# Masked attention: scores from float16 halves of scaled queries and keys

### What is the reference?

```python
def _L1_xattn_ref(queries, keys, values, mask, Wq, bq, Wk, bk, Wv, bv, Wo, bo):
    q = split_heads(queries @ Wq + bq)
    k = split_heads(keys @ Wk + bk)
    v = split_heads(values @ Wv + bv)
    scores = jnp.einsum('bhqd,bhkd->bhqk', q, k) / jnp.sqrt(jnp.float32(HD))
    scores = jnp.where(mask, jnp.float32(-1000000000000000.0), scores)
    attn = jax.nn.softmax(scores, axis=-1)
    ctx = jnp.einsum('bhqk,bhkd->bhqd', attn, v)
    ctx = ctx.transpose(0, 2, 1, 3).reshape(b, sq, d)
    return ctx @ Wo + bo
# in reference():
x = x + _L1_xattn_ref(_layernorm(x), ctx_1024, ctx_1024, mask, Wq, bq, Wk, bk, Wv, bv, Wo, bo)
```

### Which lines change?

Queries and keys are multiplied by powers of two and split into a float16 high half and a float16 low half. Scores are the sum of three float16 products: high x high, high x low and low x high. The powers come from upper bounds: peak magnitude of the weights, times 256, (for the keys times the context's peak), plus the peak of the bias. VectorE computes the peaks and bounds at the start of the layer, and TensorE spreads them over the partitions. ScalarE makes the high halves, VectorE the low halves. The weights and bias of the queries are loaded ahead of those of the values. Scaling back is folded into the factor `s_scale` at L3087.

```diff
-        k_blocks = sb("k_blocks", [P, DC, HPC, KEYS])
+        k16 = sb("k16", [P, 2, DC, KEYS], F16)
+        k_blocks = sb("k_blocks", [P, 2, DC, HPC, KEYS], F16)
+        q16 = sb("q16", [P, 2, DC, S], F16)
+        over = AcrossMax(core, ctx, "x_over", 5, 6, 7)
+        PARTS = ((0, 0), (0, 1), (1, 0))
-        KV_LOADS, LOADS = 1 + 2 + DC + 1, 2 + DC + 2
+        KV_LOADS, LOADS = 1 + 3 + 2 * DC + 1, 3
@@ sync
+                load_w(0, kv_loaded)
+                load_column(bq_col, b_q, kv_loaded)
                 load_w(2, kv_loaded)
...
-                load_w(0, loaded)
-                load_column(bq_col, b_q, loaded)
@@ tensor, after the context is turned
+                over.turn(pe, peak[:])
+                over.turn_back(pe)
@@ tensor
                 def scores(b, t):
+                    if t == 0:
+                        pe.wait_ge(q_split, 1)
+                        pe.sem_inc(q_split, -1)
                     for c in range(DC):
-                        last = nc.tensor.matmul(ps[:, SC + c, :], qT[:, c, t * P:(t + 1) * P],
-                                                k_blocks[:, c, :, bass.ds(b * SK, SK)], start=True, stop=True)
+                        for i, j in PARTS:
+                            last = nc.tensor.matmul(ps[:, SC + c, :], q16[:, i, c, t * P:(t + 1) * P],
+                                                    k_blocks[:, j, c, :, bass.ds(b * SK, SK)], start=(i == j == 0), stop=(i == 1))
@@ scalar
+                def queries_high():
+                    act.drain()
+                    nc.scalar.activation(q16[:, 0], qT[:], ACT.Copy, scale=up[:, 0:1].bitcast(F32)).then_inc(q_hi, 1)
...
                         if t == 1 and more:
                             queries_out(0)
                             queries_out(1)
+                            queries_high()
...
+                act.wait_ge(up_made, 1)
+                act.sem_inc(up_made, -1)
+                nc.scalar.activation(k16[:, 0], kT[:], ACT.Copy, scale=up[:, 1:2].bitcast(F32)).then_inc(k_hi, 1)
+                act.drain()
                 for c in range(DC):
                     for h in range(HPC):
-                        last = nc.scalar.activation(k_blocks[:, c, h, :], kT[:, c, :], ACT.Copy, scale=own_head[:, h:h + 1])
+                        last = nc.scalar.activation(k_blocks[:, 0, c, h, :], k16[:, 0, c, :], ACT.Copy, scale=own_head[:, h:h + 1])
@@ vector, start of the layer
+                dve.wait_ge(kv_loaded, 16 * KV_LOADS)
+                for i, src in enumerate((w[:, 0], w[:, 1], c_rows[:])):
+                    nc.vector.tensor_reduce(peak[:, i:i + 1], src, AX.XY, ALU.max, apply_absolute_value=True)
...
+                over.spread_out(dve)
+                over.wait(dve)
+                nc.vector.tensor_scalar(bound[:], over.all[:, 0:2], float(D), None, ALU.mult)
...
+                def queries_low():
+                    dve.wait_ge(q_hi, 1)
+                    dve.sem_inc(q_hi, -1)
+                    nc.vector.scalar_tensor_tensor(out=q16[:, 1], in0=qT[:], scalar=up_f[:, 0:1], in1=q16[:, 0],
+                                                   op0=ALU.mult, op1=ALU.subtract).then_inc(q_split, 1)
                 routes.add(dve, 0)
                 ahead.rows(dve, 0)
                 dve.drain().then_inc(rows_kept, 1)
-                dve.wait_ge(kv_loaded, 16 * KV_LOADS)
+                dve.wait_ge(k_hi, 1)
+                dve.sem_inc(k_hi, -1)
+                nc.vector.scalar_tensor_tensor(out=k16[:, 1], in0=kT[:], scalar=up_f[:, 1:2], in1=k16[:, 0],
+                                               op0=ALU.mult, op1=ALU.subtract)
...
+                for c in range(DC):
+                    for h in range(HPC):
+                        last = nc.vector.tensor_scalar(k_blocks[:, 1, c, h, :], k16[:, 1, c, :], own_head[:, h:h + 1], None, ALU.mult)
+                last.then_inc(lows_made, 1)
@@ vector, maximum
-                        scalar=HD ** -0.5, in1=low[:, bass.ds(b * TT + t, 1), :].broadcast_to([P, H, SK]),
+                        scalar=s_scale[:], in1=low[:, bass.ds(b * TT + t, 1), :].broadcast_to([P, H, SK]),
@@ vector, sequence
                     for t in range(TT):
+                        if t == 2 and more:
+                            queries_low()
                         if t + 2 < TT:
                             maximum(b, t + 2)
```

More of the change, by code:

```diff
@@ L2740, in masked_attention @@
         kT = sb("kT", [P, DC, KEYS])
-        k_blocks = sb("k_blocks", [P, DC, HPC, KEYS])
+        k16 = sb("k16", [P, 2, DC, KEYS], F16)
+        k_blocks = sb("k_blocks", [P, 2, DC, HPC, KEYS], F16)
+        q16 = sb("q16", [P, 2, DC, S], F16)
+        peak, bound = sb("peak", [P, 5]), sb("bound", [P, 2])
+        power, up, down = sb("power", [P, 2], I32), sb("up", [P, 2], I32), sb("down", [P, 2], I32)
+        s_scale = sb("s_scale", [P, 1])
         v_rows = sb("v_rows", [P, B, D])
@@ L2750, in masked_attention @@
         kv_loaded, loaded, made = lasting("kv_loaded"), lasting("loaded"), sem("made")
+        over = AcrossMax(core, ctx, "x_over", 5, 6, 7)
+        up_made, k_hi, k_split, lows_made, q_hi, q_split = (
+            sem(n) for n in ("up_made", "k_hi", "k_split", "lows_made", "q_hi", "q_split"))
+        PARTS = ((0, 0), (0, 1), (1, 0))
         pre_full, pre_out, blocks_made = sem("pre_full"), sem("pre_out"), sem("blocks_made")
@@ L2951, in _ @@
                 pe.sem_inc(blocks_made, -1)
+                pe.wait_ge(lows_made, 1)
+                pe.sem_inc(lows_made, -1)
                 pe.wait_ge(v_out, B // 2)
@@ L3052, in _ @@
                 nc.vector.memset(v_blocks[:], 1.0)
+                dve.wait_ge(kv_loaded, 16 * KV_LOADS)
+                for i, src in enumerate((w[:, 0], w[:, 1], c_rows[:])):
+                    nc.vector.tensor_reduce(peak[:, i:i + 1], src, AX.XY, ALU.max, apply_absolute_value=True)
+                for i, src in enumerate((bq_col, bk_col)):
+                    nc.vector.tensor_reduce(peak[:, 3 + i:4 + i], src[:], AX.X, ALU.max, apply_absolute_value=True)
+                dve.drain().then_inc(over.ready, 1)
+                over.spread_out(dve)
+                over.wait(dve)
+                nc.vector.tensor_scalar(bound[:], over.all[:, 0:2], float(D), None, ALU.mult)
+                dve.drain()
+                nc.vector.tensor_tensor(bound[:, 1:2], bound[:, 1:2], over.all[:, 2:3], ALU.mult)
+                dve.drain()
+                nc.vector.tensor_tensor(bound[:], bound[:], over.all[:, 3:5], ALU.add)
+                dve.drain()
+                nc.vector.tensor_scalar(bound[:], bound[:], 2.0 ** -100, None, ALU.max)
+                dve.drain()
+                nc.vector.tensor_scalar(power[:], bound[:].bitcast(I32), 23, None, ALU.arith_shift_right)
+                dve.drain()
+                nc.vector.tensor_scalar(up[:], power[:], -1.0, 2.0 * 127 + 14, ALU.mult, ALU.add)
+                nc.vector.tensor_scalar(down[:], power[:], -14.0, None, ALU.add)
+                dve.drain()
+                nc.vector.tensor_scalar(up[:], up[:], 23, None, ALU.logical_shift_left)
+                nc.vector.tensor_scalar(down[:], down[:], 23, None, ALU.logical_shift_left)
+                dve.drain().then_inc(up_made, 1)
+                up_f, down_f = up[:].bitcast(F32), down[:].bitcast(F32)
+                nc.vector.scalar_tensor_tensor(out=s_scale[:], in0=down_f[:, 0:1], scalar=HD ** -0.5, in1=down_f[:, 1:2],
+                                               op0=ALU.mult, op1=ALU.mult)
+                def queries_low():
[3 more added lines that the diff above has]
+                                                   op0=ALU.mult, op1=ALU.subtract).then_inc(q_split, 1)
                 routes.add(dve, 0)
```

### What did one profiled run look like?

The page is one execution under the profiler, slowest core; times in us unless marked ns, Lnnn a source line. Parts: engine busy times, 40 slices in busy tenths (PEclk is TensorE's granted clock), DMA queues, the critical chain, the costliest instruction groups (busy, mean ns, idle before and its releaser), DMA issues. The chain is left out here.

```text
span 1980.3 us, 40601 instructions
## 1 busy us (share of the span) xinstructions
PE 1592.1 (80%) x13654; PEld 1034.4 (52%) x13654; DVE 1476.3 (75%) x3122; ACT 1239.5 (63%) x2331; POOL 896.7 (45%) x884
## 2 busy tenths in 40 slices
PE   3889999999999999999669986033564689996777
PEld 1456666666666666665447774032333466665333
DVE  6987878788887888878565777685872787876865
ACT  2677777777777777777335785554784344444655
POOL 0546677677767767676400000065443555652000
PEclk9999999999999999999879998555676799996899
DMA  7222323232332323233032230353014111321001
GB/s 214 58 58 60 73 61 73 60 71 62 68 66 65 69 61 72 63 71 70 5 121 86 86 118 22 128 198 111 22 44 131 40 38 27 42 26 17 1 21 65
DMA packets 171125, 135.70 MB, mean 69 GB/s; under 512 B 82259, under 2 KB 153782, under 8 KB 170678
## 3 DMA queue, kind: packets, MB, share of 16 engines
q1 hardware_dynamic: 165558, 118.59, 22.9%
q0 software_dynamic: 5376, 14.69, 3.9%
HBM read 61.92 MB, written 12.58 MB: 38 GB/s over the span
## 5 line engine op out<-in xcount | busy, mean ns | idle before, releaser
L983 POOL TENSOR_TENSOR a_ops<-a_ident_down,a_top 64x256 f16<-64x256 f32 x256 | 255.4, 998 | 309.0 <-DVE a_top L765 298.9
L765 DVE TENSOR_REDUCE a_top<-ps 128x2 f32<-128x1024 f32 x256 | 312.2, 1219 | 106.9 <-DVEq L764 106.8
L620 ACT ACTIVATE a_p_hi<-ps 128x512 f16<-128x512 f32 x512 | 314.2, 614 | 78.3 <-ACTq L618 78.2
L621 ACT ACTIVATE a_probs<-ps 128x512 f32<-128x512 f32 x512 | 319.9, 625 | 0.0
L994 POOL TENSOR_TENSOR a_p_lo<-a_probs,a_p_hi 128x1024 f16<-128x1024 f32 x128 | 272.3, 2128 | 22.4 <-issue 9.1
L494 PE MATMUL ps<-a_ops 128*128 128x512 f16 x512 | 195.5, 382 | 19.0 <-PEq L489 17.4
L514 PE MATMUL ps<-a_v_hi,a_p_hi 128*128 128x65 f16 x2048 | 202.8, 196 | 3.2 <-PEq L507 3.2
L518 PE MATMUL ps<-a_v_hi,a_p_lo 128*128 128x65 f16 x2048 | 203.0, 195 | 0.0
L517 PE MATMUL ps<-a_v_lo,a_p_hi 128*128 128x64 f16 x2048 | 202.9, 194 | 0.0
L514 PEld LDWEIGHTS ps<-a_v_hi,a_p_hi 128*128 128x128 f16 x2048 | 189.8, 99 | 18.0 <-issue 4.2
L517 PEld LDWEIGHTS ps<-a_v_lo,a_p_hi 128*128 128x128 f16 x2048 | 189.0, 99 | 14.2 <-issue 0.6
(11 more groups left out here) (534 smaller groups left out, 3694.3 us busy)
## 6 DMA issues: line engine op xcount, KB each, us to landing
a_ops<-a_qk SPq DMA_DIRECT2D x384, 128.0 KB, 2.4
f_w<-in_L_ffn_W_dram SPq DMA_DIRECT2D x16, 1024.0 KB, 7.5
a_qd<-a_qk SPq DMA_DIRECT2D x128, 64.0 KB, 2.3
g_stage<-in_L_attn_gp_w_dram SPq DMA_DIRECT2D x8, 1024.0 KB, 6.5
X<-in_x_dram SPq DMA_DIRECT2D x8, 512.0 KB, 9.7
expert_rows<-gate_u SPq DMA_DIRECT2D x8, 512.0 KB, 3.0
g_stage<-in_L_attn_dp_w_dram SPq DMA_DIRECT2D x8, 512.0 KB, 7.7
expert_out<-e_c_out SPq DMA_DIRECT2D x8, 512.0 KB, 2.9
```

The source lines that it names most:

```text
L620: nc.scalar.activation(p_hi[:, h % 2, k, :], scores, ACT.Exp, bias=PROBS_UP, scale=score_scale)
L621: nc.scalar.activation(probs[:, h % 2, k, :], scores, ACT.Exp, bias=PROBS_UP, scale=score_scale).then_inc(powers_made, 1)
L765: nc.vector.tensor_reduce(top[:, c % 2, 2 * pair:2 * pair + 2], ps[:, ROW:ROW + 2, :], AX.X, ALU.max).then_inc(row_taken, 1)
L983: made = nc.gpsimd.tensor_tensor(ops[other, c % 2, i, B_Q, part * HALF:(part + 1) * HALF].rearrange("p (j q) -> p j q", q=HD), ident_down[ ...
```

### What were the times without the change?

| what | us |
|---|---|
| median of three timed executions | 1979.9 |
| lowest and highest of them | 1979.26, 1983.19 |
| profiled execution, its own time | 1982.08 |
| span of the core in that execution | 1980.3 |
| TensorE busy in the span | 1592.1 (80%) |
| VectorE busy | 1476.3 (75%) |
| ScalarE busy | 1239.5 (63%) |
| GpSimd busy | 896.7 (45%) |
| first score product of the layer starts at | 1549.4 |
| last score product of the layer starts at | 1792.4 |

### Faster or slower?

New time over old: 1.0208, so slower.

The changed kernel takes 2020.4 us (median of four; 2018.86 to 2023.37) where the kernel before takes 1980.15 us on the same runs. The ratio is 1.0208, with a 95% interval of 1.0196 to 1.0220: 40 us slower, clear of the noise. The profiled execution took 2018.86 us, with a span of 2017.1 us.

What follows compares the result with a forecast made beforehand. TensorE has little idle time in the loop, but the order of VectorE's work was taken to decide when the next scores start. 1979.9 + 20 (loop) + 7 (opening) = about 2007 us, between 1991 and 2021.

Steps and rivals of the forecast that it cites:

- A gain of 1 us a sequence from cheaper products: Where TensorE sets the pace, two or three tiles of a sequence, scores fall from 1.72 to 1.30 us: about 1 us.
- The wait behind the gathered rows: Next sequence's first tile: scores wait for low query halves VectorE makes after the gathered adds; its scaling comes 2.7 us later.
- The lower clock: TensorE's values and projection, queued behind the first scores, slip 3.5 to 4 us, partly at lower clock after idling.
- 2.8 us a sequence, 20 us in all: In the loop: net loss per sequence after subtracting the gain from cheaper products, seven times, 20 us.
- 7 us for the opening: Ahead of the loop: VectorE's weight reductions, scales and 16 low key blocks, ScalarE's blocks 4 us later; adds 7 us.
- The way to the other side: Low halves ready in time: all 32 tiles gain 0.43 us (14 us), opening costs 7, ending near 1973 us; faster 6%.

### Why was the prediction wrong in size?

The main cause of the 40 us is the place of the low halves in VectorE's program. TensorE's first scores of each next sequence waited 3.3 to 4.3 us for them, because VectorE first added the gathered rows (2.0 to 2.4 us) and took statistics; in five of the seven, TensorE then ran at half clock in the scores behind the wait or in the tile behind them. With the low halves made ahead of the gathered rows, and no other edit, the kernel took 1996.1 instead of 2020.4 us: 24.3 us belong to the place.

With no halves made in the loop and float16 products kept it took 1993.07 us, 3.0 us less. That difference understates the work of making the halves: a typical sequence took 32.37 us with them well placed and 31.22 us without, 8 us over seven sequences, but the kernel without them lost 4.8 us in two tiles at half clock that the other did not have. The 13.1 us that are left against the kernel before (1979.94 us) are not the opening of the layer alone. In that kernel's trace the opening grew by 7.1 us and the loop by 5.8 us: 1.9 us because each of 32 scalings takes 1.28 instead of 1.22 us with its factor in memory, and the two tiles at half clock.

The prediction was 2007 us, within 1991 to 2021 us. The direction and the main mechanism held, and the median of 2020.4 us lies at the range's very edge. Its price for a sequence of the loop, 2.8 us net, was too low: it was 4.8 us. Point by point:

- **A gain of 1 us a sequence from cheaper products** was subtracted. This step fails outright. With no waits in the loop the kernel with three float16 products took 1993.07 us and the one with two float32 products 1991.9 us: no gain that can be measured. TensorE was busy 91% of the loop, but from the last tile of a sequence into the next VectorE's rows followed each other without a gap, and TensorE only waited 2.66 instead of 2.16 us for its outputs. Where VectorE did wait for TensorE, in tile 1, it came 0.4 us sooner to its gathered adds, and these took 2.43 instead of 2.06 us beside GpSimd's bias addition. The products do pay behind a long wait: with the wait kept, going back to float32 raised the time from 2020.4 to 2032.3 us.
- **The wait behind the gathered rows** was said to delay VectorE's next scaling by 2.7 us a sequence: 1.2 for making the low halves, 1.5 for waiting on the scores. The mechanism is right and the term was mis-sized. The distance from one sequence's last scaling to the next one's first went from 8.9 us to 12.7 us on average, so 3.8 us. The low halves took 1.27 us, but VectorE waited 1.75 to 3.33 us for the scores: 2.06 us where the six products took 1.47 us at full clock, as handing over took the rest, and 3.33 us where they took 2.74 us at half clock.
- **The lower clock** was put into a slip of TensorE's later products of 3.5 to 4 us, which less the gain is the 2.8 us. The 3.8 us measured between the scalings agree with that slip, which is in part luck, as it stood for other instructions. Left out was what half clock costs after that: in three sequences the whole tile behind the wait ran at a granted clock of 0.50 to 0.53 and took 9.9 instead of 7.75 us. With smaller differences that is 1.0 us a sequence on average.
- **2.8 us a sequence, 20 us in all**, was the net. The trace has 33.4 us over the loop. About half of the 13 us between them is the gain that did not come, and about half the time at half clock that was left out.
- **7 us for the opening.** In the trace the way from the first load to the first scaling grew by 7.3 us, as estimated. With only the opening and the factor in memory left of the change, and float32 products, the kernel took 12.0 us more than before. In its trace the opening is 8.3 us longer, and the loop took 247.4 us from the first scaling to the last against 242.6 before: together 13 us by the two traces. Of the loop's share 1.9 us are the 32 scalings, and 1.7 the first sequence's second tile, whose float32 scores met the half clock.
- **The way to the other side**, near 1973 us if the lows were ready in time, is refuted too: with no wait at all the float16 products gave none of its 14 us.

### What carries over to other kernels?

Before cheaper products are counted as a gain, look stretch by stretch for the engine whose rows follow each other without a gap: where it is another engine, TensorE will only wait longer, even at 91% busy, and where an engine does get on sooner, ask what it then runs beside. A new result that the next products wait for should be made as early in its maker's program as its input allows; one instruction moved ahead of four others was worth 24 us here. When a change makes TensorE wait where it did not, price the products behind the wait, and the tile behind those, at half clock as well as at full.

### What did the runs show of the hardware?

The length of one wait did not tell at which clock the products behind it ran. In the changed kernel six float16 products took 1.46 us after a wait of 3.29 us, 1.47 us after 3.76 us and 2.74 us after 4.14 us; with the low halves made earlier they took 1.47 us after 1.62 us. In the kernel before, the float32 scores behind six waits of 2.15 or 2.16 us took 2.63 to 3.62 us instead of 1.88. A float16 product of 512 columns stepped by 0.43 us at the lower of the two levels (1.2 GHz), in the changed kernel at 1662 us, and by 0.216 us at the higher, in the kernel before at 501 us. The Trainium skill, page "TensorE: Matmul & The Clock Gate", section "Wait — 56ns, not 53.3ns?", gives 426.7 and 215.7 ns for 512 columns at the two clocks, and both traces agree.

VectorE slowed beside GpSimd. The low halves took 1.27 us alone, in all seven sequences of the changed kernel, and 1.81 us where they began 0.73 us before GpSimd's bias addition ended. Four gathered adds took 1.66 us alone and 2.43 us where they began 0.95 us before it ended. Both instructions read two tensors from SBUF, the on-chip memory. In the kernel with the low halves made earlier, the seven of them overlapped the bias addition by 0.57 to 1.29 us and lengthened by 0.39 to 1.11 us, each time 0.2 us less than the overlap. The Trainium skill, page "SBUF — State Buffer", section "Who interferes with whom", says that such an instruction contends with GpSimd instructions that read SBUF, and that the order of issue decides which one is blocked. These rows agree: the one that began later lost nearly the whole overlap. No run here took the bias addition away, so this is read from the rows and not shown by an experiment.

A factor held in memory instead of a constant made VectorE's scaling of 128x1024 take 1.28 instead of 1.22 us, in all 32 tiles.

Float16 in and out did not make ScalarE's key blocks faster: 9.90 us for 16 instructions of 128x512, against 9.91 us in float32.
